# Projection stage of a transformer layer: normalising and low parts on GpSimd, modulation on VectorE

### What is the reference?

```python
# x: (8, 512, 128); c: (8, 128); wmod: (128, 768)
mod = (silu(c) @ wmod).reshape(8, 6, 1, -1)
sa, ca, ga, sb, cb, gb = (mod[:, i] for i in range(6))
h = layernorm(x) * (1 + ca) + sa              # normalise, then modulate   <- the stage changed
q, k, v = split(h @ W_qkv + b_qkv)            # 16 heads of 8              <- the stage changed
x = x + ga' * (softmax(causal(q k^T / sqrt(8))) @ v @ W_out + b_out)
h = layernorm(x) * (1 + cb) + sb
x = x + gb' * moe(h)                          # 8 experts of 512, top 2
```

### What was edited?

Six of the eight normalisations (batches 2 to 7) and all sixteen low parts are done by POOL, in the order normalize(2), low_parts(0), normalize(3), low_parts(1), and so on. All eight modulations are done by VectorE with one `tensor_scalar` (multiply, add) in place of ScalarE's activation. VectorE keeps the statistics, the inverse roots, two normalisations and the rests. Three orders change too: `statistics(2)` and `statistics(3)` come ahead of the rests of batches 0 and 2, `inverse_root(1)` ahead of the clamping of the gates, and ScalarE takes the second square root ahead of the high parts of batch 0. The semaphore `mod_copied` becomes `mod_and_roots`, which also tells POOL that the inverse roots are there.

```diff
--- before.py
+++ after.py
@@ -111,7 +111,7 @@
 
         x_in = [sem(f"x_in{i}") for i in range(3)]
         w_in, c_in = sem("w_in"), sem("c_in")
-        silu_done, mod_done, mod_copied = sem("silu_done"), sem("mod_done"), sem("mod_copied")
+        silu_done, mod_done, mod_and_roots = sem("silu_done"), sem("mod_done"), sem("mod_and_roots")
         chain = sem("dve_chain")
         stats_done, var_done, root_done, norm_done = sem("stats_done"), sem("var_done"), sem("root_done"), sem("norm_done")
         aggr_done, v_copied = sem("aggr_done"), sem("v_copied")
@@ -139,6 +139,27 @@
             pool.wait_ge(set_in, 16)
             nc.gpsimd.tensor_copy(keep["above_bf"][:], keep["above"][:, L - 128:L])
             nc.gpsimd.tensor_copy(keep["ident_bf"][:], ident[:])
+
+            def normalize(b):
+                pool.wait_ge(mod_and_roots, b // 2 + 1)
+                pool.wait_ge(trans_done, b - 1)
+                for t in range(TB):
+                    at = b * TB + t
+                    last = nc.gpsimd.tensor_scalar(norm[:, b % 2, t, :], x[:, at, :], mean_var[:, at, 0:1], root[:, at:at + 1],
+                                                   ALU.subtract, ALU.mult)
+                last.then_inc(norm_done, 1)
+
+            def low_parts(b):
+                for which in range(2):
+                    pool.wait_ge(mid_done, 2 * b + which + 1)
+                    nc.gpsimd.tensor_tensor(lo[which][:, b * L:(b + 1) * L], rest[:, b % 2, which, :],
+                                            mid[which][:, b * L:(b + 1) * L], ALU.subtract).then_inc(lo_done, 1)
+
+            for b in range(2, NB):
+                normalize(b)
+                low_parts(b - 2)
+            for b in range(NB - 2, NB):
+                low_parts(b)
 
         @block.sync
         def _(sp):
@@ -177,18 +198,9 @@
                 nc.scalar.activation(root[:, tiles], var[:, tiles], ACT.Sqrt).then_inc(root_done, 1)
 
             square_root(0)
-            act.wait_ge(mod_copied, 1)
+            act.wait_ge(mod_and_roots, 1)
             act.wait_ge(w_in, 48)
 
-            def modulate(b):
-                act.wait_ge(trans_done, b + 1)
-                if b >= 2:
-                    act.wait_ge(v_done, b - 1)
-                nc.scalar.activation(hT[:, b % 2, :], trans_ps[b % 2][:], ACT.Identity,
-                                     bias=mod[:, SA, b:b + 1], scale=mod[:, CA, b:b + 1]).then_inc(hT_done, 1)
-
-            modulate(0)
-            modulate(1)
             square_root(1)
             for b in range(NB):
                 par, cols = b % 2, slice(b * L, (b + 1) * L)
@@ -196,10 +208,8 @@
                     act.wait_ge(done, b + 1)
                     nc.scalar.activation(hi[which][:, cols], acc[par][:], ACT.Identity,
                                          bias=bias_qk[:, 1 - which:2 - which]).then_inc(hi_done, 1)
-                if b in (1, 3):
+                if b in (0, 2):
                     square_root(b // 2 + 2)
-                if b + 2 < NB:
-                    modulate(b + 2)
                 act.wait_ge(v_done, b + 1)
                 nc.scalar.activation(v_all[:, TB * b:TB * (b + 1), :].rearrange("p t c -> p (t c)"), v_ps[par][:],
                                      ACT.Copy).then_inc(v_copied, 1)
@@ -236,10 +246,10 @@
                 tiles = slice(2 * TB * i, 2 * TB * (i + 1))
                 dve.wait_ge(root_done, i + 1)
                 newton_rstd(nc, step, root[:, tiles], var[:, tiles], half[:, tiles])
+                if i:
+                    nc.vector.engine_nop().then_inc(mod_and_roots, 1)
 
             def normalize(b):
-                if b >= 2:
-                    dve.wait_ge(trans_done, b - 1)
                 for t in range(TB):
                     at = b * TB + t
                     last = nc.vector.tensor_scalar(norm[:, b % 2, t, :], x[:, at, :], mean_var[:, at, 0:1], root[:, at:at + 1],
@@ -255,11 +265,12 @@
                     nc.vector.scalar_tensor_tensor(rest[:, par, which, :], acc[par][:], bias_qk[:, 1 - which:2 - which],
                                                    hi[which][:, cols], ALU.add, ALU.subtract).then_inc(rest_done, 1)
 
-            def low_parts(b):
-                for which in range(2):
-                    dve.wait_ge(mid_done, 2 * b + which + 1)
-                    nc.vector.tensor_tensor(lo[which][:, b * L:(b + 1) * L], rest[:, b % 2, which, :],
-                                            mid[which][:, b * L:(b + 1) * L], ALU.subtract).then_inc(lo_done, 1)
+            def modulate(b):
+                dve.wait_ge(trans_done, b + 1)
+                if b >= 2:
+                    dve.wait_ge(v_done, b - 1)
+                nc.vector.tensor_scalar(hT[:, b % 2, :], trans_ps[b % 2][:], mod[:, CA, b:b + 1], mod[:, SA, b:b + 1],
+                                        ALU.mult, ALU.add).then_inc(hT_done, 1)
 
             nc.vector.memset(keep["k_own"][:].rearrange("p g j n -> p (g j n)").bitcast(F32), 0.0).then_inc(rows_set, 1)
             statistics(0)
@@ -268,25 +279,24 @@
             dve.wait_ge(mod_done, 1)
             step(nc.vector.tensor_copy(mod[:].rearrange("p a b -> p (a b)"), ps[7][:, 0:6 * NB]))
             step(nc.vector.tensor_scalar(mod[:, CA, :], mod[:, CA, :], 1.0, None, ALU.add))
-            nc.vector.engine_nop().then_inc(mod_copied, 1)
+            nc.vector.engine_nop().then_inc(mod_and_roots, 1)
             normalize(1)
+            modulate(0)
+            modulate(1)
             statistics(1)
+            inverse_root(1)
             step(nc.vector.tensor_scalar(mod[:, CB, :], mod[:, CB, :], 1.0, None, ALU.add))
             clamp_gate(nc, dve, step, mod[:, GA, :], sign[:], mag[:])
             clamp_gate(nc, dve, step, mod[:, GB, :], sign[:], mag[:])
             dve.wait_ge(w_in, 48)
-            inverse_root(1)
             for b in range(NB):
-                if b + 2 < NB:
-                    normalize(b + 2)
-                batch(b)
                 if b in (0, 2):
                     statistics(b // 2 + 2)
-                if b in (1, 3):
+                batch(b)
+                if b + 2 < NB:
+                    modulate(b + 2)
+                if b in (0, 2):
                     inverse_root(b // 2 + 2)
-                if b:
-                    low_parts(b - 1)
-            low_parts(NB - 1)
 
         @block.tensor
         def _(pe):
@@ -321,7 +331,7 @@
             transpose_batch(0, 0, True)
             transpose_batch(1, 1, True)
             pe.wait_ge(wqk_done, 1)
-            pe.wait_ge(mod_copied, 1)
+            pe.wait_ge(mod_and_roots, 1)
             for b in range(2):
                 project_batch(b, b, True)
                 transpose_batch(b + 2, b, False)
```

### What does the profiler show before the change?

The page is one execution under the profiler, slowest core; times in us unless marked ns, Lnnn a source line. Parts: engine busy times, 40 slices in busy tenths (PEclk is TensorE's granted clock), DMA queues, the critical chain, the costliest instruction groups (busy, mean ns, idle before and its releaser), DMA issues. The chain is left out here.

```text
span 676.1 us, 15011 instructions
## 1 busy us (share of the span) xinstructions
PE 562.8 (83%) x3989; PEld 364.6 (54%) x3990; DVE 507.1 (75%) x1509; ACT 398.0 (59%) x746; POOL 281.9 (42%) x505
## 2 busy tenths in 40 slices
PE   4586999999999999999575651399999999999920
PEld 3351344444444444443364651288888888888820
DVE  8998888888888888887049889588666666666627
ACT  3680577777767667768322876355555555555524
POOL 3000344444444433444256000256777777666410
PEclk9985899999999999999975555799999999999965
DMA  6282483222222222221597910011111111111149
GB/s 176 96 274 99 162 267 129 80 79 81 91 83 86 84 84 80 79 80 45 151 266 229 282 37 0 13 43 44 48 49 41 49 43 47 44 47 46 35 133 254
DMA packets 68876, 68.50 MB, mean 101 GB/s; under 512 B 7128, under 2 KB 56808, under 8 KB 68824
## 3 DMA queue, kind: packets, MB, share of 16 engines
q1 hardware_dynamic: 62208, 55.48, 26.6%
q0 software_dynamic: 4576, 9.38, 4.9%
q10 hardware_dynamic: 2056, 3.21, 1.8%
HBM read 37.68 MB, written 30.21 MB: 100 GB/s over the span
## 5 line engine op out<-in xcount | busy, mean ns | idle before, releaser
L473 DVE CUSTOM_DVE_ANT_0 b_unused<-b_max_ps,above 128x512 f32<-128x512 f32 (+2 forms) x384 | 181.7, 511 | 31.1 <-PE b_max_ps L500 23.4
L641 POOL TENSOR_SCALAR_AFFINE_SELECT b_probs<-b_probs 128x256 f32<-128x256 f32 (+1 forms) x320 | 107.9, 361 | 210.3 <-ACT b_probs L603 197.8
L603 ACT ACTIVATE b_probs<-b_ab_ps 128x1024 f32<-128x1024 f32 x128 | 130.8, 1023 | 64.2 <-PE b_ab_ps L524 64.0
L500 PE MATMUL b_max_ps<-k_own,q_pack 128*128 128x512 bf16 (+3 forms) x512 | 127.6, 314 | 9.2 <-PEq L90 4.9
L1247 POOL DMA_INDIRECT d_h<-h_rows,src x71 | 69.0, 972 | 87.2 <-POOLq L668 66.1
L500 PEld LDWEIGHTS b_max_ps<-k_own,q_pack 128*128 128x128 bf16 x512 | 42.6, 99 | 103.3 <-DVE b_row_max L473 78.1
L554 PE MATMUL b_o_ps<-b_probs,v_aug 128*32 128x512 f32 (+3 forms) x1024 | 94.9, 444 | 2.1 <-ACT out_T L614 2.1
L1253 POOL DMA_INDIRECT y_rows<-d_y,dst x71 | 70.2, 988 | 46.4 <-DVE d_y L1421 42.7
L1407 DVE TENSOR_TENSOR d_g<-d_silu,d_ps 128x512 f32<-128x512 f32 x71 | 48.8, 687 | 44.4 <-ACT d_silu L1356 27.2
L524 PE MATMUL b_ab_ps<-q_pack,k_own 128*128 128x512 bf16 (+2 forms) x384 | 77.4, 312 | 0.0
L1413 DVE TENSOR_TENSOR d_g_lo<-d_ps,d_g_hi 128x512 fp32r<-128x512 f32 x71 | 49.1, 691 | 22.5 <-ACT d_g_hi L1362 22.4
(11 more groups left out here) (207 smaller groups left out, 984.5 us busy)
## 6 DMA issues: line engine op xcount, KB each, us to landing
sums<-out_T SPq DMA_DIRECT2D x32, 256.0 KB, 2.1
q_pack<-q_rows SPq DMA_DIRECT2D x64, 98.0 KB
k_rows<-pieces SPq DMA_DIRECT2D x24, 256.0 KB, 3.1
q_rows<-pieces SPq DMA_DIRECT2D x24, 256.0 KB, 3.3
k_own<-k_rows SPq DMA_DIRECT2D x64, 96.0 KB
w_lo<-in_w_T SPq DMA_DIRECT2D x4, 1024.0 KB, 9.7
a_x<-in_x SPq DMA_DIRECT2D x4, 512.0 KB, 4.7
c_pv<-sums SPq DMA_DIRECT2D x8, 256.0 KB, 13.6
```

Of the source, the lines that this page charges most:

```text
L473: last = nc.vector.tensor_tensor_reduce(unused[:, at, c:c + n], max_ps[at][:, c:c + n], above[:, L - n:L], 1.0, -LOWEST, ALU.add, ALU.max, ...
L500: last = nc.tensor.matmul(bank[:, c:c + 128 * (i + 1)], q_pack[:, gv, j // 2, i * 128:(i + 1) * 128], k_own[:, gv, j, 0:128 * (i + 1)], st ...
L603: nc.scalar.activation(probs[:, g % 2, j // 2, 1024 * (j % 2):1024 * (j % 2 + 1)], ab_ps[:, 1024 * (j % 2):1024 * (j % 2 + 1)], ACT.Exp, s ...
L641: nc.gpsimd.affine_select(out=p, in_=p, pattern=pattern, compare_op=ALU.is_ge, fill=0.0, base=0, channel_multiplier=-1).then_inc(masked, 1)
```

### How fast was the old version?

| | |
|---|---|
| time, median of 3 runs | 676.88 us (675.4 to 677.67) |
| the profiled execution | 677.8 us, span 676.1 us |
| busy share of the span: PE, DVE, ACT, POOL | 83%, 75%, 59%, 42% |
| DVE busy in 16 to 21, 21 to 26, 26 to 31, 31 to 36, 36 to 41 us (of 5) | 4.76, 4.76, 4.96, 4.80, 4.99 us |
| PE busy in the same stretches | 2.68, 3.50, 3.69, 2.22, 5.00 us |
| POOL busy in 15 to 55 us | 0 |
| start of the k projection of batches 1 to 7 on PE | 18.95, 23.72, 28.31, 34.52, 39.36, 42.48, 45.10 us |
| the k projection of batches 1, 3, 5 and 7 (L314, two passes) | 1.02 us each |
| granted PE clock in 26 to 31, 31 to 36, 36 to 41, 41 to 46 us | 1.00, 0.86, 0.80, 1.00 |
| granted PE clock in 52 to 72 us | 0.50 |

### Did it help?

Change in run time: +1.9%.

| | before | after |
|---|---|---|
| time, median | 677.26 us (4 runs, 675.4 to 677.67) | 689.02 us (4 runs, 687.34 to 692.51) |
| ratio, 95% interval | | 1.0186 [1.0142, 1.023] |
| profiled execution, span | 677.8, 676.1 us | 692.51, 690.8 us |
| first matmul of attention | 52.78 us | 66.25 us |
| span behind it | 623.3 us | 624.5 us |

The kernel became slower by 12.6 us (the ratio applied to 677.3 us; 9.6 to 15.6 by its interval). The profiled execution after is the longest of its four, 3.5 us above their median; in which stage is not known. The profiled execution loses 14.7 us of span, 13.5 us of them ahead of attention.

The account below looks back on a forecast made before the run. The prediction took VectorE to bound the projection phase, with the moved work then in series on POOL: 676.9 + 3 (later end of the phase) + 2 (lower PE clock) = 682 us, range 676 to 689, chance of slower 0.68.

Parts of the forecast that it names:

- Where it acts: Only the projection phase, bounded by VectorE from 16 to 41 us; its gain or loss passes whole into the time.
- The mechanism: In projection, moved work lands on POOL in series; low parts, normalise, transpose, project loop at 4.1 to 4.5 us a batch.
- Price of a low part: On POOL in projection: 1.26 us for a 128x512 subtraction, so two low parts take 2.5 us a batch.
- Price of a normalised tile: On POOL in projection: VectorE's 0.34 us taken over, 1.4 us a batch, 3.9 us with the low parts.
- The start of the chain: Early projection: first rests at 22 us instead of 18.3, batch 2's projection near 27.8 us instead of 23.7.
- Loop time and clock: Projection: 4.1 to 4.5 us a batch, last low part near 55.5 us, +3; PE's lower clock about +2 us.
- The move of the modulation: In projection, VectorE gains eight modulations of about 0.7 us, 5.6 us; ScalarE loses 6.2 us.

### Why the prediction had the direction right and the size wrong

The prediction said slower by 5 us, to 682 us. Measured were 689.0 us, slower by 12.6 us.

- **Where it acts: right.** It said that only the projection phase changes and that its loss passes whole into the time. In the profiled runs, of which the one after is 3.5 us longer than its median, attention starts at 66.25 instead of 52.78 us, and what lies behind takes 624.5 instead of 623.3 us.
- **The mechanism: right.** It said that the moved work lands on POOL in series, and that low parts, normalise, transpose, project would become the loop. In the kernel after POOL is busy for 37.0 of the 47.8 us from its first tile to its last, and PE waits 13.2 us for its tiles.
- **Price of a low part: nearly right, from a row that was misread.** It was put at 1.26 us from what was called POOL's subtraction in a later phase. That row (L892) is a multiplication of two f32 tiles. The low part, a subtraction with one bf16 operand and a bf16 output, took 1.16 us, so the loan of another operation's price happened to cost only 0.1 us.
- **Price of a normalised tile: the step that failed.** It was taken at VectorE's 0.34 us, with no row of POOL for that operation. It took 0.80 us (0.79 to 0.82 us in all 24 tiles), so normalising a batch took 3.1 us instead of 1.4, and POOL's load was 5.4 us a batch instead of 3.9. The price of one operation was taken over to another engine, and this is the main part of the missing loss: with half of POOL's normalising left out, so that its load is the 3.9 us forecast, the loss was 7.9 us instead of 12.6, and the intervals of the two don't touch.
- **The start of the chain: right up to that tile.** The first rests began at 22.9 us (forecast 22), the first low parts ended at 26.7 us (26). Then the normalisation ended at 29.8 instead of 27 us and batch 2's projection began at 30.35 instead of 27.8 us. PE idled 2.8 us ahead of that transpose and not 5, as the slow tile had already put off the projection of batch 1 (21.75 us, 18.95 before), and the clock fell all the same.
- **Loop time and clock: too low.** One stretch at the lower clock was allowed for, 2 us in all. The k projections of batches 1, 2, 4 and 6 took 1.9 us each instead of 1.02, each behind 2.8 to 3.6 us in which PE idled. (The length of one idle stretch doesn't decide it alone: with half the normalising left out, PE idled 3.1 us ahead of batch 1 and its k projection took 1.02 us.) The projections came 5.75 us apart (30.35 to 59.08 us in five batches), against 4.3 us before (23.72 to 45.10 us). These five turns are 7.3 us of the profiled loss, and the late start of batch 2 is 6.6 us of it. With half the normalising left out they came 4.8 us apart, against a forecast of 4.1 to 4.5, which over five batches is 1.5 to 3.5 us of the loss. How much of that is the clock stays open: with extra matmuls that brought the clock back to 1.00 from 35 to 55 us POOL worked without a pause from 38 to 54 us, at 5.3 us a batch, and the loss was 10.4 us, but its interval of 7.1 to 13.7 us covers that of the change itself.

The main cause of the measured outcome is that POOL took over work for which it needs 5.4 us a batch, in an order in which PE's next transpose stands behind it: PE waited 13.2 us for POOL's tiles. VectorE had spent 4 x 0.34 + 2 x 0.68 = 2.7 us a batch on that work, while the projections came 4.4 us apart (18.95 to 45.10 us in six batches).

What is shown clear of noise is about half of the loss. With half of POOL's normalising left out 4.7 of the 12.6 us came back, and with nothing on POOL, modulation on VectorE and the new orders kept, 6.4 us. The other 6.2 us are lost even with POOL idle; VectorE was then full (9.8 of 10 us busy), with 6.4 us of modulations added to it. The loss isn't a sum of such parts, though, as each kernel has its own bound: in the change itself VectorE was not full, and how the part that isn't normalising divides between late statistics, the place of the modulation, the low parts and the clock stays open. With the statistics put back, and the gates moved, behind the first rests the loss was 9.8 us, and with the low parts alone on POOL 8.7 us; the intervals of both overlap that of the change. So no step towards POOL was shown to gain anything.

With both on POOL but the modulation back on ScalarE 21.2 us were lost. The timeline shows a circle through ScalarE's queue: the middle parts stood behind a modulation that waited for POOL, and POOL's low parts waited for the middle parts, 8.0 to 8.4 us a turn. The move of the modulation, which the prediction counted only as cost on VectorE, saved about 9 us, given the rest.

The Trainium skill's "GPSIMD Engine Reference" (§ 4.1 Engine selection) puts GpSimd at about half VectorE's speed for elementwise work with two inputs and roughly at line rate with one. For two inputs the trace agrees: 1.16 against 0.68 us, 1.7 times. For the normalisation, one tensor and two per-partition scalars, it doesn't: 0.80 against 0.34 us is 2.4 times, and the measurement decides. By that rule the prediction's 1.4 us a batch would have stood.

### What carries over to other kernels?

Price work for the engine that it moves to by a row of that engine with the same operation; without such a row, forecast both with VectorE's price and with twice it, since here the difference was 1.7 us a batch, and leaving out 1.6 us a batch gave back 4.7 us of the time. Before work goes to an idle engine, check that its total per turn stays below the period of the others (here 5.4 against 4.4 us), and that what the next stage waits for (here the normalised tile) doesn't stand behind slower work in its queue. The first alone was not enough here: with POOL at 3.9 us a batch 7.9 us were still lost. Before an operation is moved between two engines, follow what stands behind it in the old queue: the same modulation cost about 9 us more on the engine where POOL's next inputs stood behind it.

### What did the runs show of the hardware?

VectorE slows where POOL subtracts beside it. In the kernel with the low parts on POOL and normalising on VectorE, single normalised tiles took up to 1.19 us and four of them 2.31 us; with the low parts on VectorE too all tiles took 0.34 us. In the kernel after, a VectorE product of two 128x8 operands in SBUF (L58) took 1.08 us and ended when POOL's subtraction did, at 26.7 us:

```profile
24.42 2.27 POOL L155 TENSOR_TENSOR pieces<-a_rest,pieces 128x512 bf16<-128x512 f32 x2 [3.62 <-ACT pieces L218]
...
25.63 1.08 DVE L58 TENSOR_TENSOR a_half<-a_half,a_var 128x8 f32<-128x8 f32 x1
```

The same product with nothing on POOL:

```profile
25.70 0.17 DVE L58 TENSOR_TENSOR a_half<-a_half,a_var 128x8 f32<-128x8 f32 x1
```

The modulations, which read PSUM, kept their 0.80 us beside POOL's subtraction (from 24.55 to 25.35 us in the kernel with the low parts alone on POOL, which subtracted from 24.72 us). The rests, which read PSUM and one SBUF tile, kept their 0.75 us (in the kernel with the modulation on ScalarE one ran from 32.47 us within POOL's subtraction from 31.36 to 33.63 us). POOL wasn't seen to wait: its sixteen subtractions took 1.15 to 1.17 us each in these kernels. This agrees with the Trainium skill, "SBUF — State Buffer" (§ Who interferes with whom): VectorE and GpSimd share a pair of ports as an exclusive lock, taken by a VectorE instruction with two SBUF inputs or in a two-port mode, which `tensor_scalar` can enter, and the later of the two blocks until the other is done; of the two sides only VectorE's is seen here.

This is a large part of why no gain came of taking 10.2 us of low parts off VectorE. Its normalising rose from 8.1 to 12.1 us in the same 29 instructions, and the small products in the inverse roots (L57 and L58, from 14 to 57 us) from 1.0 to 3.3 us, together 6.3 us. Only the low parts of batches 0 to 3, half of the 10.2 us, had stood ahead of VectorE's last modulation, and so that modulation came later without them (at 50.65 instead of 49.24 us). The other half was taken off the last turns, where VectorE was then no longer full (7.85 of 10 us busy from 45 to 55 us).
